# Adjacency product with residual and layer norm: three issuing queues for the loads instead of two

## The diff under test

The eight issues of `x` and `u` move from the head of ScalarE's program to the head of GpSimd's, ahead of its constants. The chunks of `adj` are counted through all groups; those with an even number are issued by Sync, those with an odd number by ScalarE ahead of its other work. The waits for `adj_used` are the same, each in the program that issues the chunk. Sizes, semaphores and the work of TensorE and VectorE stay.

```diff
-        def sync_program(sp):
+        def issue_adj(engine, mine):
             for g, (blocks, _) in enumerate(GROUPS):
                 for i, (before, count, at, first) in enumerate(chunks_of(g)):
+                    if (CHUNKS_BEFORE[g] + i) % 2 != mine:
+                        continue
                     width = count * blocks * P
                     if g == 1:
-                        sp.wait_ge(adj_used, first_group_chunks_under(at + width))
+                        engine.wait_ge(adj_used, first_group_chunks_under(at + width))
                     block = adj[first:first + width * P].rearrange("(p c) -> p c", p=P)
-                    sp.dma_start(adj_ring[:, at:at + width], block).then_inc(adj_loaded[g][i], 16)
+                    engine.dma_start(adj_ring[:, at:at + width], block).then_inc(adj_loaded[g][i], 16)
+
+        def sync_program(sp):
+            issue_adj(sp, 0)
...
         def gpsimd_program(pool):
+            for part in range(PARTS):
+                cols = slice(part * 2 * PART_TILES * D, (part + 1) * 2 * PART_TILES * D)
+                pool.dma_start(x_and_u[:, cols], xu[part]).then_inc(xu_loaded[part], 16)
             nc.gpsimd.memset(eps[:], EPS).then_inc(eps_ready, 1)
...
         def scalar_program(act):
-            for part in range(PARTS):
-                cols = slice(part * 2 * PART_TILES * D, (part + 1) * 2 * PART_TILES * D)
-                act.dma_start(x_and_u[:, cols], xu[part]).then_inc(xu_loaded[part], 16)
+            issue_adj(act, 1)
             act.wait_ge(eps_ready, 1)
```

## What the kernel has to compute

```python
keep = (u >= 0.1)
x_drop = x * keep / (1.0 - 0.1)
y = x + adj @ x_drop                 # adj is 8192 x 8192
out = (y - mean(y)) / sqrt(var(y) + 1e-5)   # over the 64 columns of each row
```

## Where the time went without the edit

| what | before |
|---|---|
| median of 3 runs | 123.67 us |
| the profiled execution's own time | 123.9 us |
| span of its slowest core, core 4 | 122.6 us |
| spans of the 8 cores | 120.8 to 122.6 us |
| TensorE busy | 73.1 us (60%) |
| VectorE, ScalarE, GpSimd busy | 16.1, 2.2, 1.1 us |
| read from HBM, mean rate over the span | 37.75 MB, 310 GB/s |
| queue q1, that of Sync | 33.59 MB, 81.8% of 16 DMA engines |
| queue q10, that of ScalarE | 4.42 MB, 11.0% of 16 DMA engines |

### Profiler output for the unedited kernel

The page is one execution under the profiler, slowest core; times in us unless marked ns, Lnnn a source line. Parts: engine busy times, 40 slices in busy tenths (PEclk is TensorE's granted clock), DMA queues, the critical chain, the costliest instruction groups (busy, mean ns, idle before and its releaser), DMA issues.

```text
span 122.6 us, 939 instructions; the slowest of 8 cores (120.8 to 122.6 us)
## 1 busy us (share of the span) xinstructions
PE 73.1 (60%) x402; PEld 27.4 (22%) x402; DVE 16.1 (13%) x48; ACT 2.2 (2%) x4; POOL 1.1 (1%) x8
## 2 busy tenths in 40 slices
PE   0004846496177556566666678829765466976890
PEld 0001101011012011111111125203222122274790
DVE  0003123023123020000000114300000000053003
ACT  0000000000000000000000001300000000000000
POOL 3000000000000000000000000000000000000000
PEclk9999998559955899999999999985999999999999
DMA  3999999999999999999999999999999999999611
GB/s 72 278 273 305 321 307 333 334 356 361 330 354 342 335 345 345 347 337 342 329 347 347 322 352 346 349 331 328 340 331 316 312 355 341 344 344 324 247 43 55
DMA packets 6627, 38.06 MB, mean 310 GB/s; under 512 B 864, under 2 KB 1248, under 8 KB 3296
## 3 DMA queue, kind: packets, MB, share of 16 engines
q1 hardware_dynamic: 5328, 33.59, 81.8%
q10 hardware_dynamic: 1296, 4.42, 11.0%
HBM read 37.75 MB, written 0.26 MB: 310 GB/s over the span
## 4 chain that ended last, share of the span: by engine, by line
DMA 57%; SPq 34%; PE 5%; issue 1%; DVE 1%; ACT 0%
DMA adj_ring<-adj_chunks 57%; SPq L136 34%; PE acc L174 4%; PE back L206 1%; DVE normed L260 0%; ACT std L167 0%; DVE stats L246 0%; PE back L181 0%; DVE mean_var L251 0%; DVE rstd L255 0%
## 5 line engine op out<-in xcount | busy, mean ns | idle before, releaser
L174 PE MATMUL acc<-adj_ring,x_and_u 128*64 128x512 f32 (+2 forms) x376 | 69.8, 509 | 45.8 <-DMA adj_ring<-adj_chunks 34.9
L174 PEld LDWEIGHTS acc<-adj_ring,x_and_u 128*64 128x64 f32 x376 | 24.3, 145 | 89.9 <-DMA adj_ring<-adj_chunks 59.5
L223 DVE SCALAR_TENSOR_TENSOR x_and_u<-x_and_u 128x512 f32<-128x512 f32 x8 | 5.5, 693 | 34.6 <-DMA x_and_u<-xu 34.6
L234 DVE COPY acc_sb<-acc 128x512 f32<-128x512 f32 (+2 forms) x3 | 1.5, 514 | 61.8 <-PE acc L174 61.8
L228 DVE TENSOR_SCALAR x_and_u<-x_and_u 128x512 f32<-128x512 f32 x8 | 3.4, 427 | 0.3
L181 PE MATMUL back<-twofold,acc_sb 128*128 128x64 f32 x16 | 2.4, 281 | 0.7 <-DVE acc_sb L234 0.7
L167 ACT ACT_TABLE_LOAD x1 | 1.3, 1283 | 76.1 <-DVE mean_var L251 76.1
L181 PEld LDWEIGHTS back<-twofold,acc_sb 128*128 128x128 f32 x16 | 2.0, 191 | 2.0 <-DVE acc_sb L234 1.4
L260 DVE TENSOR_SCALAR normed<-summed,mean_var,rstd 128x64 f32<-128x64 f32 x7 | 1.7, 310 | 0.1
L167 ACT ACTIVATE std<-mean_var,eps 128x4 f32<-128x4 f32 (+2 forms) x3 | 0.9, 296 | 42.2 <-DVE mean_var L251 42.2
L239 DVE TENSOR_TENSOR summed<-back,x_and_u 128x256 f32<-128x256 f32 (+1 forms) x2 | 0.8, 392 | 4.7 <-PE back L181 4.7
(11 more groups left out here) (6 smaller groups left out, 0.7 us busy)
## 6 DMA issues: line engine op xcount, KB each, us to landing
adj_ring<-adj_chunks SPq DMA_DIRECT2D x16, 1024.0 KB, 37.5
adj_ring<-adj_chunks SPq DMA_DIRECT2D x10, 1152.0 KB, 37.3
x_and_u<-xu ACTq DMA_DIRECT2D x8, 512.0 KB, 23.7
adj_ring<-adj_chunks SPq DMA_DIRECT2D x3, 768.0 KB, 35.3
adj_ring<-adj_chunks SPq DMA_DIRECT2D x1, 704.0 KB, 34.2
adj_ring<-adj_chunks SPq DMA_DIRECT2D x1, 576.0 KB, 32.4
adj_ring<-adj_chunks SPq DMA_DIRECT2D x1, 448.0 KB, 30.0
adj_ring<-adj_chunks SPq DMA_DIRECT2D x1, 320.0 KB, 28.4
```

The lines of the kernel that those rows point to most:

```text
L174: return nc.tensor.matmul(acc[g][half * D:(half + 1) * D, 0:cols], drop_tile(t), adj_ring[:, at:at + cols], start=first, stop=last)
L223: nc.vector.scalar_tensor_tensor(out=x_and_u[:, u_cols], in0=x_and_u[:, u_cols], scalar=P_DROP, in1=x_and_u[:, x_cols], op0=ALU.is_ge, op1 ...
L234: nc.vector.tensor_copy(acc_sb[:, 0:blocks * P], acc[g][:, 0:blocks * P]).then_inc(acc_copied, 1)
```

## Measured

Slower: a run takes 1.9% more time than it did.

The kernel with the change took 125.97 us (median of 6 runs, 125.61 to 126.83), the kernel before 123.56 us beside it: a ratio of 1.019, 95% interval 1.016 to 1.022, so 2.4 us slower. The profiled execution took 126.83 us; its spans are 121.9 to 125.5 us, core 4 the longest.

The account below looks back on a forecast made before the run. The DMA engines were taken to bound the kernel from about 10 us to the loads' end, 37.75 MB in about 112 us. With 0.5 us of gain allowed for two queues, it predicted 123.2 us, range 121.2 to 125.8.

Parts of the forecast that it names:

- half a microsecond of gain: Loads of adj: two queues that always have work ready were allowed half a per cent more rate, 0.5 us.
- the term for the end: End of the loads: chunks landing in pairs can cost or spare some tenths of a microsecond.
- a backlog of TensorE: After the last awaited chunk of adj: 3.25 us of products, then some 4 us of turning back, normalising and storing.
- The rate: All loads: a second busy queue shows neither gain nor loss; 37.75 MB at 338 GB/s stay about 112 us.
- The forecast's own fifth: Loads of x and u: their queue gets a fifth of the bytes instead of a third, last part near 60 us.
- The feared rival: Loads until 60 us: GpSimd's third queue keeps 320 GB/s, costing 3 us, so 126.7 us; slower by over 0.5% had 0.33.

## Afterwards

### Why the prediction was wrong

The change made the kernel 2.4 us slower (125.97 against 123.56 us), where half a microsecond of gain was forecast, and the time lies just above the forecast range, which ended at 125.8 us.

**The main cause is the order in which the chunks of the last two groups land.** Chunks are dealt in pairs, one to Sync and the next to ScalarE, and the two queues are served alike (15.50 and 15.40 MB by 107.4 us on core 1), so the two chunks of a pair land together: the first of them waits for the bytes of the second. The last chunk of group 1 shares the engines with the first of the last group, 0.75 MiB, or 2.3 us at 337 GB/s, that is not needed yet. TensorE gets its work in larger pieces and later, and is left with the whole last group to do near the end of the loads. With `x` and `u` moved to GpSimd and all chunks on Sync, but each pair of the last two groups issued in swapped order, the kernel took 125.93 us (1.012 of the kernel before); with the chunks on Sync in order it took 123.97 us (0.997). The difference, 1.5% or 1.8 us (1.0 to 2.7 us with the two intervals combined), comes from the order of issue alone, with one queue of `adj` in both. Some 0.7 us of it may be loads that end later: with the order swapped each core still moved 1.70 MB from 112 us on, against 1.47 MB, in the one trace of each. The pairs within group 1 matter about as much as what comes with the last group: with group 0 alone dealt the kernel took 1.003 of the kernel before, with groups 0 and 1 dealt and the last group on Sync 1.012, with all dealt 1.019.

**The step that failed** is the term for the end: that chunks landing in pairs "can cost or spare some tenths". By the swapped order that term is 1.8 us, and no row was given for its size. The forecast took the loads' end as the kernel's end, and a backlog of TensorE behind it as fixed at some 3 us. The backlog is set by when group 1 is complete, since its turning back (VectorE copies the group's sums, TensorE multiplies them back) stands between TensorE and the last group. On core 2 the turning back began 3.59 us later, the last group's products started 3.6 us later and ran through without a wait, and they ended 1.9 us later, of which loads that ended later explain at most 0.8 us (1.78 MB from 112 us on, against 1.51 MB).

**The rate: right to 1%.** The engines carry the same bytes at nearly the same rate: on core 4, from 10 to 60 us and from 60 to 112 us, it is 337 GB/s with the change and without it. The page "DMA: Bandwidth & Descriptors" of the Trainium skill, section "Rules for kernel authors", says that spreading transfers over the issuing engines does not help the bandwidth, as all run on the same 16 DMA engines; the trace agrees. The half per cent of gain that was allowed for did not come. The mean of the eight cores from 10 to 60 us is 338 GB/s with `x` and `u` moved alone and 336 with the change. With `x` and `u` on GpSimd, dealing group 0 alone took 1.003 of the kernel before, against 0.997 without it: 0.6%, or 0.7 us, for three busy queues and late `x` and `u` together. 2 GB/s of 337 over 50 us are 0.3 us of it; the rest was not taken apart.

**`x` and `u`: right in kind, later than forecast, and nearly harmless.** They were to arrive near 60 us; the last part reached VectorE at 72.1 us. The forecast's own fifth of 337 GB/s makes 62 us for 4.19 MB, counted from issues between 1.2 and 5.1 us, so 60 us was a few us short by its own sum. TensorE had the slack but for a part of the 0.6%: with group 0 alone dealt they were as late (69.9 us) and the kernel took 124.64 us, 1.003 of the kernel before. That GpSimd's constants stand behind eight issues cost nothing either: the move of `x` and `u` alone took 0.997 of the kernel before.

**The feared rival did not happen.** It had the third queue hold the rate at 320 GB/s until 60 us. Core 4 reached 344 GB/s in the stretch from 20 to 30 us with all three queues busy.

The parts add up: 0.997 for moving `x` and `u`, 0.6% for dealing group 0, 1.5% for the order in the last two groups make 1.018, where 1.019 was measured. As each is known to some 0.3 to 0.7% only, so close a sum is luck.

**TensorE's clock makes it worse on the slowest cores.** On core 4 the 16 row tiles that end group 1 took 8.29 us (32 instructions), where the rate of 4.09 us for 24 on core 2 would make 5.5 us. The granted clock of the stretch from 100 to 112 us is 0.72, a mix of 2.4 and 1.2 GHz; TensorE had been idle for 4.25 us when these products began. Core 6 shows the same. First the change on core 4 and core 6, then core 6 before:

```profile
104.52 8.29 PE L181 MATMUL acc<-adj_ring,x_and_u 128*64 128x384 f32 x32 [4.25 <-DMA adj_ring<-adj_chunks]
104.29 8.30 PE L181 MATMUL acc<-adj_ring,x_and_u 128*64 128x384 f32 x32 [2.93 <-DMA adj_ring<-adj_chunks]
...
100.17 7.18 PE L174 MATMUL acc<-adj_ring,x_and_u 128*64 128x384 f32 x32 [2.62 <-DMA adj_ring<-adj_chunks]
```

Before, a slow stretch there was hidden behind loads: core 6 took 7.18 us for the same 32 instructions, but from 100.17 us on, and its span was 122.1 us. In the change it is part of the backlog at the end, some 2.8 us on core 4, and cores 4 and 6 are the longest by far (125.5 and 125.3 us, the other six 121.9 to 123.5 us). The longest cores set the kernel's time, so a good part of the 2.4 us goes this way. The lower clock comes with landing in pairs: from 60 to 112 us its mean over the eight cores is 0.97 before and 0.98 with `x` and `u` moved alone, but 0.90 with the change and 0.87 with the order swapped on one queue. What the clock costs by itself is read from the trace alone; no run held it fixed.

What stays open: cutting each chunk by columns over both queues keeps the order, but took 126.97 us (1.022 of the kernel before), 2.5% or 3.1 us more than with one queue in order. Its packets are half as long and its rate is lower by 2% up to 60 us; 2.0 MB instead of 1.5 MB were left at 112 us, which makes some 1.6 us of that. Besides, 1.6 MB of later chunks had been moved before the last chunk of group 1 was complete, as many as in the change (1.5 MB), against 0.9 MB with one queue. So it is not shown that landing in order would win the loss back with two queues, and why two queues let more bytes pass ahead of an awaited chunk was not settled. Dealing two chunks at a time to each queue, which puts the landing further out of order, was expected to cost 128 us or more and took some 126.9 us, not told apart from the change; so the loss does not simply grow with the disorder.

### What to carry to other kernels

When transfers bound a kernel, ask in which order they complete, not only how fast they run: here two queues that were served alike delivered in pairs, and a consumer that takes chunks in order got the first of each pair late by its partner's bytes. Look first at a stage boundary near the end of the loads, as the work behind it cannot start before the last chunk of the stage. Here a single queue kept the engines as busy (337 GB/s) and kept the order for free.

### What the runs showed of the hardware that was not expected

Cutting each chunk into partitions 0 to 63 on one queue and 64 to 127 on the other lowered the rate from 336 GB/s with the change to 249 (mean of the eight cores, 10 to 60 us), with the 16 DMA engines as busy (share 1.02 on core 4), and the kernel took 161.58 us at the least. Cutting the same chunks by columns, with 128 partitions in either half, kept 332 GB/s. Why partitions cost this much was not settled. The page "DMA: Bandwidth & Descriptors" of the Trainium skill, section "Rules for kernel authors", advises against two transfers to disjoint partition halves, because they use the same engines and so serialize; here they did worse than that, since the rate fell by 26%.

Two queues with chunks of the same size stay level: on core 1, in the change, they had moved 15.50 and 15.40 MB by 107.4 us. The section "Queues, rings and completion order" of the same page of the Trainium skill has each DMA engine go round between the queues that have work, and the trace agrees.
